# Two graph attention layers on one core: h formed for two graphs per product, items in pairs of one layer

## The chip, the cores and the metric

The kernel runs on 1 core of one Trainium2 chip. The metric is the device time in microseconds of that core, as the median of several executions. Beside them one execution was taken by the hardware profiler; all rows below are from its trace. Engines are TensorE (PE, with its weight loads as PEld), VectorE (DVE), ScalarE (ACT), GpSimd (POOL) and SyncE (SP), which issues all transfers.

## What is computed

32 graphs of 256 nodes with 256 features go through two layers of masked attention with a residual and a layer norm. One layer, for every graph b:

```python
Q = x @ Wq; K = x @ Wk; V = x @ Wv
sc = jnp.einsum('bld,bmd->blm', Q, K) * scale
mask = adj == 0
sc = jnp.where(mask, -jnp.inf, sc)
sc = jnp.where(all_inf, 0.0, sc)          # rows without a neighbour
w = jax.nn.softmax(sc, axis=-1)
out = jnp.einsum('blm,bmd->bld', w, V)
y = x + out @ Wo + bo
return layer_norm(y, gamma, beta)
```

The second layer takes the first one's output and the same adj.

## The kernel before

The weights are folded once at the start: A = Wq Wk^T (scaled) and C = Wv Wo, for each layer. For an item (layer, graph) the kernel then forms h = A^T x^T, the scores x h and the values x C, in one product of 512 columns whose moving operand is h beside C (tiles hc_hi and hc_lo), the softmax, its transpose, and the product with the values. Every f32 operand is split into a high and a low half (suffixes _hi and _lo), and a product is three: low by high, high by low, high by high. ScalarE makes the high halves, VectorE the low ones of h, of the transposed softmax (pt) and of the values (v), and GpSimd the low half of x (xt_lo), mostly.

64 items are worked in ORDER, one a slot. The order of every engine's work is written by hand: each engine has a function slot(k, turn) that issues, in program order, its part of the items k + 1, k, k − 1, k − 2 and k − 3. Semaphores count items. Before, in the steady part, items of layer 0 and of layer 1 alternate: (0, b), (1, b − 3), (0, b + 1), ... The loop body has 8 slots.

In slot k, for item k, the engines do this:

- TensorE: h of item k + 1 (project, 12 products of 256 columns into ps_h), transposes of the softmax of k − 1 (ps_pt), scores and values of k (12 of 512 columns into ps_sv, in two halves c), and the product of pt and v of k − 1 (into ps_o or ps_xt).
- VectorE: residual of k − 2 (y and its mean), hc_lo, pt_lo, in slots of layer 0 the mask from adj (make_mask), then for each half c of the scores a reciprocal and the masking with its row maximum, the centring of k − 2, v_lo, and, when item k − 3 is of layer 0, the block transpose of its output (blocks).
- ScalarE: hc_hi, pt_hi, the squares of k − 2, exp and v_hi for both halves, and the normalising of k − 2; the high half of x of item k + 2 stands at the head of a slot for layer 0, and behind the squares for layer 1.
- GpSimd: add of beta for k − 3 (x_mid in layer 0, x_out in layer 1), var and rstd of k − 2 (deviation), x_bias of k, and xt_lo of k + 2: ahead of var for layer 0, behind rstd for layer 1.
- SP: loads of xt_in, x_in and adj for the graph four on, the bounce of blocks through DRAM and back (xt_mid, which is x transposed for layer 1), and the stores of x_out.

Graphs in TURNED go to layer 1 by blocks, bounce and xt_mid; the others (UNTURNED) are transposed by TensorE. x_out is a single tile: GpSimd's add of beta in layer 1 waits on the semaphore stored until the store of the one before has landed. ps_h is one bank of PSUM.

Of the kernel before, what the change touches and what calls it, by code (L numbers as in the profile page):

```python
# [26 lines left out]
F32 = mybir.dt.float32  # L27
F32R = mybir.dt.float32r
# [5 lines left out]
P = 128  # L34
# [9 lines left out]
class Item:  # L44


    def __init__(self, layer, n, b, n2, n4, b4, round, mask, turned, b2, due):
        self.layer, self.n, self.b = layer, n, b
        self.turned, self.b2, self.due = turned, b2, due
        self.n2, self.n4, self.b4, self.round = n2, n4, b4, round  # L50
# [12 lines left out]
def gnn_two_layers(nc, x, x_t, adj, weights, out):  # L63
# [6 lines left out]
    FIRST, BODY = 10, 8  # L70
# [3 lines left out]
               for k in range(FIRST - 4, FIRST + BODY + 2) for t in range(TURNS))  # L74

    SPARE, SPARE_MASK = (0, B - 5), 4
    LAST = ITEMS - 1
    QUADS, QUAD = 4, 32
    TURNED = range(3, B - 3)
    IN_PLACE = range(5, 56)  # L80
    ON_SCALAR = [*IN_PLACE, *range(ITEMS - 5, ITEMS - 2)]
    EARLY = POS[0, B - 2]
# [4 lines left out]
    def item(k, turn):  # L87

        if not 0 <= k < ITEMS:
            return None  # L90
        layer, b = ORDER[k]
        return Item(layer, n=turn * BODY + k, b=turn * (BODY // 2) + b, n2=k % 2, n4=k % 4, b4=b % 4,
                    round=turn + b // 4, mask=SPARE_MASK if b in SPARE and isinstance(turn, int) else b % 4,
# [3 lines left out]
    def wait_items(eng, sem, it, lag=0):  # L97
# [3 lines left out]
        eng.wait_ge(sem, it.n + (1 - lag))  # L101

# [10 lines left out]
    with ExitStack() as ctx:  # L113
# [17 lines left out]
        hc_hi = [[sb(f"hc_hi{l}{i}", [P, DC, 2, L], F32R) for i in range(2)] for l in range(LAYERS)]  # L131
        hc_lo = [[sb(f"hc_lo{l}{i}", [P, DC, 2, L], F32R) for i in range(2)] for l in range(LAYERS)]
# [9 lines left out]
        mask = [sb(f"mask{i}", [P, LC, L], BF16) for i in range(5)]  # L142
# [8 lines left out]
        xt_hi = [sb(f"xt_hi{i}", [P, DC, L], F32R) for i in range(4)]  # L151
        xt_lo = [sb(f"xt_lo{i}", [P, DC, L], F32R) for i in range(4)]
# [25 lines left out]
        A_READY, C_READY, COPIED = (2, 5), (3, 6), (4, 7)  # L178
# [4 lines left out]
        last_pt_hi, last_pt_lo = xt_hi[(LAST - 1) % 4], xt_lo[(LAST - 1) % 4]  # L183
# [68 lines left out]
        def _(sp):  # L252
# [43 lines left out]
            def slot(k, turn):  # L296
                old = item(k - 2, turn)
                if old is not None and old.layer == 0 and ORDER[k - 2][1] + 4 < B:
                    wait_items(sp, xt_lo_done, old)
# [644 lines left out]
```

## Time and profile before

| | us |
|---|---|
| median of 3 runs (417.09 to 419.12) | 418.3 |
| the profiled execution | 417.69 |
| its span, first to last instruction | 415.9 |
| TensorE busy in the span | 404.8 |
| VectorE busy | 351.7 |
| ScalarE busy | 320.0 |
| GpSimd busy | 308.6 |

The mean granted clock of TensorE was 0.994. A busy TensorE is not a fast one: the products are pipelined, and a row's duration (0.28 us for 256 columns) is longer than the distance to the next row's start. The pace is read from starts. A wait of another engine costs nothing unless TensorE waits in the end.

### The profile page before, as it was taken

How to read it: one execution, taken by the hardware profiler on the slowest of the kernel's cores; microseconds unless marked ns; L12 is line 12 of the kernel's file. 1: busy time of each engine (PE TensorE's matmuls, PEld its weight loads, DVE VectorE, ACT ScalarE, POOL GpSimd, SP SyncE). 2: the span in 40 equal slices, each digit the busy share in tenths (PEclk: the TensorE clock that was granted, in tenths of full speed). 3: DMA queues.
4: the chain of work that ended last, by engine and by line, in shares of the span. 5: the costliest groups of instructions: out<-in, count | busy, mean ns of one | idle time of the engine just before them, and what ended most of it. 6: DMA issues, size and time to landing. Idle time of an engine off the chain costs nothing.

```text
span 415.9 us, 9357 instructions
## 1 busy us (share of the span) xinstructions
PE 404.8 (97%) x2642; PEld 369.3 (89%) x2642; DVE 351.7 (85%) x1168; ACT 320.0 (77%) x949; POOL 308.6 (74%) x327
## 2 busy tenths in 40 slices
PE   7999998999999999999999999999999999999993
PEld 6998987999999999999999999999999999999983
DVE  1579888798888889898888989888898988898887
ACT  3567667787888888888888888988888798776774
POOL 1556787778877777887777888777788887878654
PEclk9999999999999999999999999999999999999997
DMA  8953203253244444333344432434443344220012
GB/s 252 329 177 123 82 28 127 77 151 101 87 145 134 144 151 142 111 102 124 126 151 151 134 110 100 136 126 151 151 128 110 100 144 128 78 76 27 1 33 95
DMA packets 55384, 50.37 MB, mean 121 GB/s; under 512 B 3136, under 2 KB 52032, under 8 KB 55360
## 3 DMA queue, kind: packets, MB, share of 16 engines
q1 hardware_dynamic: 55360, 50.08, 38.0%
q8 instruction: 11, 0.18, 0.2%
q14 instruction: 13, 0.11, 0.1%
HBM read 34.87 MB, written 15.20 MB: 120 GB/s over the span
## 4 chain that ended last, share of the span: by engine, by line
PE 86%; DVE 6%; ACT 3%; issue 2%; DMA 1%; POOL 1%; SPq 0%; POOLq 0%; DVEq 0%
PE ps_sv L438 39%; PE ps_h L349 20%; PE ps_o L349 11%; PE ps_xt L349 9%; PE ps_pt L333 6%; DMA xt_in<-in_x_t_dram 1%; ACT prob L590 1%; ACT square L547 1%; DVE mask L775 1%; DVE y L713 1%; PE ps_xt L333 1%; ACT v_hi L597 1%; DVE v_lo L656 1%; DVE blocks L768 1%; DVE centred L676 1%
## 5 line engine op out<-in xcount | busy, mean ns | idle before, releaser
L438 PE MATMUL ps_sv<-hc_hi,xt_lo 128*128 128x512 f32 x252 | 103.4, 410 | 0.0
L590 ACT ACTIVATE prob<-ps_sv,neg_max 128x256 f32<-128x256 f32 x128 | 60.9, 476 | 53.9 <-DVE neg_max L701 52.7
L438 PE MATMUL ps_sv<-hc_hi,xt_hi 128*128 128x512 f32 x252 | 99.2, 394 | 0.0
L438 PE MATMUL ps_sv<-hc_lo,xt_hi 128*128 128x512 f32 x252 | 99.0, 393 | 0.0
L349 PE MATMUL ps_h<-xt_hi,a_lo 128*128 128x256 f32 x248 | 71.4, 288 | 0.5 <-POOL xt_lo L832 0.5
L349 PE MATMUL ps_h<-xt_hi,a_hi 128*128 128x256 f32 x248 | 70.1, 283 | 0.0
L349 PE MATMUL ps_h<-xt_lo,a_hi 128*128 128x256 f32 x248 | 70.1, 283 | 0.0
L656 DVE TENSOR_TENSOR v_lo<-ps_sv,v_hi 128x512 fp32r<-128x512 f32 x64 | 44.2, 691 | 23.6 <-ACT v_hi L597 23.5
L849 POOL TENSOR_TENSOR x_mid<-normal,beta 128x512 f32<-128x512 f32 x32 | 41.3, 1292 | 25.7 <-ACT normal L556 25.1
L438 PEld LDWEIGHTS ps_sv<-hc_hi,xt_hi 128*128 128x128 f32 x252 | 47.3, 188 | 10.1
L438 PEld LDWEIGHTS ps_sv<-hc_lo,xt_hi 128*128 128x128 f32 x252 | 47.5, 189 | 8.6
L438 PEld LDWEIGHTS ps_sv<-hc_hi,xt_lo 128*128 128x128 f32 x252 | 47.5, 188 | 8.3
L701 DVE CUSTOM_DVE_ANT_0 ps_sv<-ps_sv,mask 128x256 f32<-128x256 f32 x128 | 52.7, 414 | 0.0
L835 POOL TENSOR_TENSOR xt_lo<-xt_in,xt_hi 128x512 fp32r<-128x512 f32 x31 | 40.5, 1305 | 16.3 <-ACT xt_hi L540 16.3
L871 POOL TENSOR_TENSOR var_eps<-square_sum,d_eps 128x2 f32<-128x2 f32 x64 | 20.3, 317 | 40.7 <-ACT square L547 40.7
L556 ACT ACTIVATE normal<-centred,rstd 128x256 f32<-128x256 f32 x108 | 49.4, 512 | 1.1 <-issue 0.5
L873 POOL TENSOR_TENSOR rstd<-var_eps,minus_half 128x2 f32<-128x2 f32 x64 | 46.2, 722 | 5.0
L524 ACT ACTIVATE hc_hi<-ps_h 128x512 fp32r<-128x512 f32 x62 | 37.1, 598 | 15.2 <-PE ps_h L349 13.9
L597 ACT ACTIVATE v_hi<-ps_sv 128x256 fp32r<-128x256 f32 x128 | 48.5, 379 | 0.0
L349 PEld LDWEIGHTS ps_h<-xt_hi,a_lo 128*128 128x128 f32 x248 | 47.4, 191 | 0.7 <-POOL xt_lo L832 0.7
L349 PEld LDWEIGHTS ps_h<-xt_lo,a_hi 128*128 128x128 f32 x248 | 47.5, 191 | 0.0
L349 PEld LDWEIGHTS ps_h<-xt_hi,a_hi 128*128 128x128 f32 x248 | 47.4, 191 | 0.0
(134 smaller groups left out, 1170.1 us busy)
## 6 DMA issues: line engine op xcount, KB each, us to landing
xt_in<-in_x_t_dram SPq DMA_DIRECT2D x32, 256.0 KB, 3.7
adj_in<-in_adj_dram SPq DMA_DIRECT2D x32, 256.0 KB, 4.8
x_in<-in_x_dram SPq DMA_DIRECT2D x32, 256.0 KB, 4.6
out_dram<-x_out SPq DMA_DIRECT2D x30, 256.0 KB, 4.7
bounce<-blocks SPq DMA_DIRECT2D x26, 256.0 KB, 2.0
xt_mid<-bounce SPq DMA_DIRECT2D x26, 256.0 KB, 2.8
w_WqT<-in_L_WqT_dram SPq DMA_DIRECT2D x2, 256.0 KB, 4.2
w_WkT<-in_L_WkT_dram SPq DMA_DIRECT2D x2, 256.0 KB, 4.7
```

What stands on the lines that cost most here:

```text
L333: last = nc.tensor.transpose(dst[:, f, r * P:(r + 1) * P], src[:, r, f * P:(f + 1) * P], ident[:])
L349: last = nc.tensor.matmul(dst, h[:, f, rows], g[:, f, :], start=(i == 0), stop=(i == len(terms) - 1))
L438: last = nc.tensor.matmul(ps_sv[it.n2][:, c, :, :], u[:, f, rows], w[:, f, :, :], start=(i == 0), stop=(i == len(terms) - 1))
L524: nc.scalar.activation(dst, src, ACT.Copy).then_inc(done, 1)
L556: last = nc.scalar.activation(normal[it.n2][:, c, :], centred[it.n2][:, c, :], ACT.Identity, scale=rstd[it.n2][:, c:c + 1])
L590: last = nc.scalar.activation(prob[:, c, :], ps_sv[it.n2][:, c, 0, :], ACT.Exp, scale=-1.0, bias=neg_max[it.n2][:, c:c + 1], accum_out=row ...
L597: last = nc.scalar.activation(v_hi[it.n2][:, c, :], ps_sv[it.n2][:, c, 1, :], ACT.Copy)
L656: nc.vector.tensor_tensor(dst, src, hi.bitcast(F32), ALU.subtract).then_inc(done, 1)
L701: nc.vector.tensor_tensor_reduce(out=ps_sv[it.n2][:, c, 0, :], in0=ps_sv[it.n2][:, c, 0, :], in1=mask[it.mask][:, c, :], scale=1.0, scalar ...
L835: nc.gpsimd.tensor_tensor(xt_lo[it.n4][:], xt_in[it.b4][:], xt_hi[it.n4][:].bitcast(F32), ALU.subtract).then_inc(xt_lo_done, 1)
L849: nc.gpsimd.tensor_tensor(x_mid[it.b4][:], normal[it.n2][:], per_row(beta[0]), ALU.add).then_inc(mid_done, 1)
L873: nc.gpsimd.tensor_tensor(rstd[it.n2][:], var_eps[it.n2][:], minus_half[:], ALU.pow).then_inc(rstd_done, 1)
```

## The change

Items come in pairs of one layer: (0, b), (0, b + 1), (1, b − 4), (1, b − 3), and the loop body has 16 slots. Items 8 to 59 are PAIRED. For them h is formed for two graphs at a time: in slot k, TensorE makes half the rows of h of a whole pair, 6 products of 512 columns whose moving operand is x of both graphs (project_pair). Item n of a pair stands for the half n % 2: the first half is made in slot n − 2, the second in the next slot, and both are needed by the scores of either graph. hc_hi and hc_lo hold h of both graphs and C between them in one tile per layer, so the scores of an even item read slots 0 and 2 of it, those of an odd item 1 and 2, and the second copy of C and the instructions that made it fall away.

xt_hi and xt_lo get eight buffers instead of four, and x of a paired item is halved four slots ahead instead of two. From slot 7 on, and in slot 5, both halves of x stand behind the squares and behind rstd for both layers (late_x). The mask of an odd layer-0 item stays in the middle of its slot; that of an even one is made at the end of the slot two ahead, into eight buffers instead of five. Centring is always behind the masking of the second half. SP loads xt_in two slots earlier in its order. TURNED is graphs 4 to 29 instead of 3 to 28, ON_SCALAR (items normalised by ScalarE) 7 to 61.

```diff
-    order = [(0, b) for b in range(5)] + [(1, 0), (1, 1)]
-    for b in range(5, graphs - 1):
-        order += [(0, b), (1, b - 3)]
-    return order[:-1] + [(0, graphs - 1)] + [(1, b) for b in range(graphs - 5, graphs)]
+    order = [(0, b) for b in range(6)] + [(1, 0), (1, 1)]
+    for b in range(6, graphs, 2):
+        order += [(0, b), (0, b + 1), (1, b - 4), (1, b - 3)]
+    return order + [(1, b) for b in range(graphs - 4, graphs)]
...
+    PAIRED = range(8, 60)
...
+    def next_x(k):
+
+        if k < 5:
+            return [k + 2]
+        if k in (5, 6):
+            return [k + 2, 8] if k == 5 else [9, 10]
+        if k + 4 in PAIRED:
+            return [k + 4]
+        return [k + 2] if PAIRED.stop <= k + 2 < ITEMS else []
+
+    def late_x(k):
+
+        return k == PAIRED.start - 3 or k >= PAIRED.start - 1
+
+    def next_h(k):
+
+        if k < PAIRED.start - 1 or PAIRED.stop <= k + 1 < ITEMS:
+            return k + 1
+        return k + 2 if k + 2 in PAIRED else None
...
+            def project_pair(it, r):
+
+                wait_items(pe, xt_lo_done, it, lag=r - 1)
+                wait_items(pe, h_lo_done, it, lag=1)
+                rows, first = slice(r * P, (r + 1) * P), it.n8 - r
+                terms = [(a, xt, f) for f in range(DC)
+                         for a, xt in ((a_lo, xt_hi_all), (a_hi, xt_lo_all), (a_hi, xt_hi_all))]
+                for i, (a, xt, f) in enumerate(terms):
+                    last = nc.tensor.matmul(ps_h[:], a[it.layer][:, f, rows], xt[:, first:first + 2, f, :],
+                                            start=(i == 0), stop=(i == len(terms) - 1))
+                last.then_inc(h_psum, 1)
...
-                        last = nc.tensor.matmul(ps_sv[it.n2][:, c, :, :], u[:, f, rows], w[:, f, :, :],
+                        last = nc.tensor.matmul(ps_sv[it.n2][:, c, :, :], u[:, f, rows], w[:, f, H_AND_C[it.n2], :],
...
-                if it.layer == 0 and k > 0:
+                if it.layer == 0 and k > 0 and not (k in PAIRED and k % 2 == 0):
                     make_mask(it)
...
+                if k % 2 == 0 and k + 2 in PAIRED and ORDER[k + 2][0] == 0:
+                    make_mask(item(k + 2, turn))
...
-                early = later is not None and (later.layer == 0 or later.turned and k >= EARLY)
-                if early:
-                    if k + 1 in UNTURNED:
-                        wait_items(pool, xt_lo_done, later, lag=1)
-                    low_half_of_x(later)
+                for n in next_x(k):
+                    if ORDER[n][0] == 0 and not late_x(k):
+                        low_half_of_next_x(n, turn)
                 if old is not None:
                     deviation(old)
-                if later is not None and later.turned and not early:
-                    low_half_of_x(later)
+                for n in next_x(k):
+                    if ORDER[n][0] == 1 and n not in UNTURNED or ORDER[n][0] == 0 and late_x(k):
+                        low_half_of_next_x(n, turn)
```

GpSimd's instructions, in a slot of layer 0 in the loop, before. A row is a line of the kernel, the instruction, what it writes and what it reads, and its shape; ISA and REGISTER_ALU rows set up waits.

```order
L854 TENSOR_TENSOR x_out<-normal,beta 128x512
L101 REGISTER_ALU
L835 TENSOR_TENSOR xt_lo<-xt_in,xt_hi 128x512
L101 REGISTER_ALU
L871 TENSOR_TENSOR var_eps<-square_sum,d_eps 128x2
L873 TENSOR_TENSOR rstd<-var_eps,minus_half 128x2
L860 ISA
L865 TENSOR_TENSOR x_bias<-x_in,bo 128x512
```

And after, in the slot of an odd item of layer 0:

```order
L904 TENSOR_TENSOR x_out<-normal,beta 128x512
L100 REGISTER_ALU
L921 TENSOR_TENSOR var_eps<-square_sum,d_eps 128x2
L923 TENSOR_TENSOR rstd<-var_eps,minus_half 128x2
L100 REGISTER_ALU
L878 TENSOR_TENSOR xt_lo<-xt_in,xt_hi 128x512
L910 ISA
L915 TENSOR_TENSOR x_bias<-x_in,bo 128x512
```

The low half of x of layer 0 has moved from ahead of var and rstd to behind them.

VectorE's instructions at the end of a slot of layer 1 and the beginning of the next, before:

```order
L676 SCALAR_TENSOR_TENSOR centred<-ps_o,neg_mean,gamma 128x256 x2
L656 TENSOR_TENSOR v_lo<-ps_sv,v_hi 128x512
L765 REGISTER_ALU
L768 STREAM_TRANSPOSE blocks<-x_mid 128x4x4x32
L713 SCALAR_TENSOR_TENSOR ps_xt,y_sum<-ps_xt,row_inv,x_bias 128x256 x2
L723 TENSOR_SCALAR neg_mean<-y_sum 128x1 x2
```

And after, at the end of the slot of an even item of layer 1:

```order
L719 SCALAR_TENSOR_TENSOR centred<-ps_o,neg_mean,gamma 128x256 x2
L699 TENSOR_TENSOR v_lo<-ps_sv,v_hi 128x512
L818 TENSOR_SCALAR mask<-adj_in 128x512
L756 SCALAR_TENSOR_TENSOR ps_xt,y_sum<-ps_xt,row_inv,x_bias 128x256 x2
L766 TENSOR_SCALAR neg_mean<-y_sum 128x1 x2
```

A mask stands there now; blocks stands at the end of the next two slots.

SP's transfers in the loop, before, from one bounce to the next store:

```order
L308 DMA bounce<-blocks 128x512
L314 DMA xt_mid<-bounce 128x4x128
L101 REGISTER_ALU
L254 ISA
L254 DMA xt_in<-in_x_t_dram 128x2x256
L254 DMA x_in<-in_x_dram 128x2x256
L303 REGISTER_ALU
L254 DMA adj_in<-in_adj_dram 128x2x256
L311 ISA
L311 DMA out_dram<-x_out 128x2x256
```

And after, from the second bounce of a period to the second of its two stores:

```order
L333 DMA bounce<-blocks 128x512
L339 DMA xt_mid<-bounce 128x4x128
L100 REGISTER_ALU
L278 ISA
L278 DMA xt_in<-in_x_t_dram 128x2x256
L336 ISA
L336 DMA out_dram<-x_out 128x2x256
L278 DMA x_in<-in_x_dram 128x2x256
L328 REGISTER_ALU
L278 DMA adj_in<-in_adj_dram 128x2x256
L336 ISA
L336 DMA out_dram<-x_out 128x2x256
```

The two stores of a period follow each other with one slot between them, and the first stands behind bounce, xt_mid and xt_in.

## Rows read from the trace of the kernel before

**Rows 1.** The page: span, busy us by engine, granted clock in 40 slices.

```profile
span 415.9 us, 9357 instructions
...
PE 404.8 (97%) x2642; PEld 369.3 (89%) x2642; DVE 351.7 (85%) x1168; ACT 320.0 (77%) x949; POOL 308.6 (74%) x327
...
PEclk9999999999999999999999999999999999999997
```

**Rows 2.** Chain that ended last, in time order: start us, us, what.

```profile
71.14 1.70 PE ps_h L349 x12
...
85.46 2.76 PE ps_sv L438 x12
...
89.66 1.44 PE ps_h L349 x12
...
95.73 1.48 PE ps_h L349 x12
...
353.60 2.76 PE ps_sv L438 x12
```

**Rows 3.** Timeline of TensorE, h's first product: start us, us, instruction, shape.

```profile
205.32 0.33 PE L349 MATMUL ps_h<-xt_hi,a_lo 128*128 128x256 f32 x1
```

**Rows 4.** Timeline of VectorE, two slots; idle before it in brackets.

```profile
200.55 0.48 DVE L713 SCALAR_TENSOR_TENSOR ps_o<-ps_o,row_inv,x_bias 128x256 f32<-128x256 f32 x1
...
204.09 0.16 DVE L697 RECIPROCAL row_inv<-row_sum 128x1 f32<-128x1 f32 x1 [0.69 <-PE ps_sv L438]
...
206.16 1.13 DVE L768 STREAM_TRANSPOSE blocks<-x_mid 128x512 f32<-128x512 f32 x1
207.20 0.46 DVE L713 SCALAR_TENSOR_TENSOR ps_xt<-ps_xt,row_inv,x_bias 128x256 f32<-128x256 f32 x1
...
209.49 0.42 DVE L775 TENSOR_SCALAR mask<-adj_in 128x512 bf16<-128x512 int32 x1
```

**Rows 5.** Timeline of ScalarE, the first square of the same two slots.

```profile
201.86 0.48 ACT L547 ACTIVATE square<-ps_o,neg_mean 128x256 f32<-128x256 f32 x1
...
208.41 0.47 ACT L547 ACTIVATE square<-ps_xt,neg_mean 128x256 f32<-128x256 f32 x1 [0.32 <-DVE neg_mean L723]
```

**Rows 6.** Timeline of GpSimd, the same two slots.

```profile
202.96 0.20 POOL L871 TENSOR_TENSOR var_eps<-square_sum,d_eps 128x2 f32<-128x2 f32 x1 [0.89 <-ACT square L547]
...
203.91 1.29 POOL L832 TENSOR_TENSOR xt_lo<-xt_mid,xt_hi 128x512 fp32r<-128x512 f32 x1
205.16 1.29 POOL L865 TENSOR_TENSOR x_bias<-x_mid,bo 128x512 f32<-128x512 f32 x1
...
209.51 0.45 POOL L871 TENSOR_TENSOR var_eps<-square_sum,d_eps 128x2 f32<-128x2 f32 x1 [0.34 <-ACT square L547]
210.03 0.70 POOL L873 TENSOR_TENSOR rstd<-var_eps,minus_half 128x2 f32<-128x2 f32 x1
```

**Rows 7.** Timeline of VectorE in the head.

```profile
61.39 1.25 DVE L775 TENSOR_SCALAR mask<-adj_in 128x512 bf16<-128x512 int32 x1
...
66.56 0.45 DVE L713 SCALAR_TENSOR_TENSOR ps_o<-ps_o,row_inv,x_bias 128x256 f32<-128x256 f32 x1
```

**Rows 8.** Timeline of GpSimd in the head.

```profile
61.06 1.30 POOL L835 TENSOR_TENSOR xt_lo<-xt_in,xt_hi 128x512 fp32r<-128x512 f32 x1
```

**Rows 9.** Timeline of TensorE in the head: transposes of two slots that follow each other.

```profile
65.00 0.60 PE L333 MATMUL ps_pt<-ident,prob 128*128 128x128 f32 x4
...
72.68 0.60 PE L333 MATMUL ps_pt<-ident,prob 128*128 128x128 f32 x4
```

**Rows 10.** Groups by line and form: count, then busy us, mean ns, idle before.

```profile
L650 DVE CAST hc_lo<-hc_lo 128x512 fp32r<-128x512 f32 x2 | 2.3, 1146 | 0.0
```

**Rows 11.** Timeline of SP's queue: start us, us to issue.

```profile
207.31 0.35 SPq L308 DMA_DIRECT2D bounce<-blocks  x1
...
209.96 0.38 SPq L254 DMA_DIRECT2D xt_in<-in_x_t_dram  x1
```

**Rows 12.** Transfers issued from 205 to 218 us: KB, us to landing.

```profile
x_in<-in_x_dram SPq DMA_DIRECT2D x1, 256.0 KB, 4.5
```

More of the change, by code:

```diff
@@ L91, in item @@
         layer, b = ORDER[k]
[L92 to L93 removed]
+        return Item(layer, n=turn * BODY + k, b=turn * (BODY // 2) + b, n2=k % 2, n8=k % 8, b4=b % 4,
+                    round=turn * 2 + b // 4, mask=b % 8,
                     turned=b in TURNED, b2=(b - TURNED.start) % 2,
@@ L141, in gnn_two_layers @@
         adj_in = [sb(f"adj_in{i}", [P, LC, L], I32) for i in range(4)]
-        mask = [sb(f"mask{i}", [P, LC, L], BF16) for i in range(5)]
+        mask = [sb(f"mask{i}", [P, LC, L], BF16) for i in range(8)]
         x_mid = [sb(f"x_mid{i}", [P, LC, D]) for i in range(4)]
@@ L296, in slot @@
             def slot(k, turn):
-                old = item(k - 2, turn)
+                it, old = item(k, turn), item(k - 2, turn)
+                if it.layer == 0 and ORDER[k][1] + 4 < B:
+                    wait_items(sp, xt_lo_done, it)
+                    load(xt_in[it.b4], xt_rows[it.b + 4], xt_loaded[it.b4])
                 if old is not None and old.layer == 0 and ORDER[k - 2][1] + 4 < B:
-                    wait_items(sp, xt_lo_done, old)
-                    load(xt_in[old.b4], xt_rows[old.b + 4], xt_loaded[old.b4])
                     wait_items(sp, x_bias_done, old)
@@ L452, in slot @@
                     combine_weights(1, 1)
-                if later is not None and later.layer == 1 and not later.turned:
-                    if k + 2 == POS[1, 0]:
-                        pe.wait_ge(w_lo_done, A_READY[1])
-                    if k + 2 == UNTURNED[TURNED.start]:
-                        pe.wait_ge(centred_done, IN_PLACE.stop)
-                        pe.wait_ge(square_done, IN_PLACE.stop)
-                    pe.wait_ge(mid_done, later.b + 1)
-                    transpose4(ps_xt, x_mid[later.b4]).then_inc(xt_psum, 1)
+                for n in next_x(k):
+                    if n in UNTURNED:
+                        transpose_mid(item(n, turn), n)
                 if k > 0:
@@ L464, in slot @@
                     first_values()
+                if k == PAIRED.start - 2:
+                    project_pair(item(PAIRED.start, 0), 0)
                 if k == LAST:
@@ L566, in slot @@
             def slot(k, turn):
-                it, before, after, later, old, added = (item(k + d, turn) for d in (0, -1, 1, 2, -2, -4))
-                if later is not None and (later.layer == 0 or later.turned and k >= EARLY):
-                    high_half_of_x(later)
-                if after is not None:
-                    high_half_of_h(after, k + 1)
-                if k == 0:
-                    copy_c(0)
+                it, before, old, added = (item(k + d, turn) for d in (0, -1, -2, -4))
+                for n in next_x(k):
+                    if ORDER[n][0] == 0 and not late_x(k):
+                        high_half_of_x(item(n, turn))
+                if next_h(k) is not None:
+                    high_half_of_h(item(next_h(k), turn), next_h(k))
                 if before is not None:
@@ L580, in slot @@
                     square_rows(old, k - 2, 1).then_inc(square_done, 1)
-                if later is not None and later.layer == 1 and not (later.turned and k >= EARLY):
-                    high_half_of_x(later)
+                for n in next_x(k):
+                    if ORDER[n][0] == 1 or late_x(k):
+                        high_half_of_x(item(n, turn))
                 if k == 2:
@@ L598, in slot @@
                 last.then_inc(v_hi_done, 1)
+                if k == PAIRED.start - 2:
+                    high_half_of_h(item(PAIRED.start, 0), PAIRED.start)
                 if k == LAST:
```

153 lines of the change are left out of this document (85 added, 68 removed).

## The prediction

> **What bounds the kernel now.** I read the page's busy shares first, then the chain of work that ended last in order of time, then two slots in the middle engine by engine, then the one place in the head where TensorE stands still. TensorE is busy for 97% of the span and VectorE for 85% [rows 1]. The chain shows what that means: the scores of one item follow those of the next at a steady pace, 44 slots from 85.46 to 353.60, so 268.14 / 44 = 6.094 us a slot, TensorE without a gap, at the granted clock of 9 tenths or more, its upper level of 2.4 GHz [rows 1, 2]. A term that is to count must shorten TensorE's stream or make TensorE wait.
>
> It is nearer to waiting than the shares tell. In every second slot the product for h takes 1.48 us instead of 1.44 [rows 2]. The reason is in the slot that ends at 205.32: GpSimd's xt_lo of the next layer-1 item starts at 203.91, ends at 205.20, and TensorE's first h product is at 205.32 [rows 3, 6]. GpSimd gets there by a chain: residual on VectorE (200.55), squares on ScalarE (201.86), var (202.96), rstd, xt_lo [rows 4 to 6]. So the low half of x behind rstd arrives 0.04 us late even in the slots in which VectorE is early. In the other slots VectorE is late: blocks (206.16, 1.13 us) pushes the residual to 207.20, which is 1.88 after the slot's start at 205.32, where the early slot has 200.55 − 199.23 = 1.32 (199.23 is 205.32 less one slot) [rows 3, 4]. There the x of layer 0 is halved ahead of rstd, and it doesn't matter.
>
> **The product in pairs.** The 12 products of 256 columns take 1.44 us, the 12 of 512 columns of a score 2.76 [rows 2]. An item's half of a pair is six of 512, 1.38. That is 0.06 an item, 52 paired items, −3.1 us, all of it on TensorE. The strided moving operand is not in the trace; between nothing and all of the gain lost, I take nothing lost, since scores and h read words of the same type.
>
> By the Trainium skill, TensorE: Matmul & The Clock Gate, Back-to-back issue gap, a lone product takes N / 2.4 + 2.5 ns, 109 and 216 ns, so a pair would save 0.03 us and 26 pairs 0.8 us. The rows have 120 and 230 ns a product, and the saving of 3.1 goes by them; with the page's figure the forecast would be 2.3 us higher.
>
> **The copies of C** that fall away are two of 1.15 us on VectorE in the head, and two on ScalarE [rows 10]. I cost them at nothing, bounds −1.1 and 0: TensorE combines weights and transposes there meanwhile.
>
> **x of layer 0 behind squares and rstd.** Call the four slots of the new period A (layer 0, even graph), B (layer 0, odd), C (layer 1, even), D (layer 1, odd). x is now halved four slots ahead, but the first half product of a pair reads both graphs. So the x of an odd item, made in B or D, is needed at the start of the very next slot. Blocks stands at the end of D and of A. VectorE is set right again in each slot by the wait for the second score half (204.09, idle 0.69 before it), so two in a row don't add up, but the residual of A and of B is late as at 207.20 now [rows 4].
>
> In B the chain is then: start + 1.88 residual; squares 1.21 later (208.41), var at 209.51, rstd at 210.03 for 0.70, so 3.53 from residual to rstd done; xt_lo 1.29; 0.12 to the product: 6.82 [rows 4 to 6]. var takes 0.45 there, not 0.20, because the mask of this slot runs at the same moment (209.49); that stays so. TensorE's new slot is 6.094 − 0.06 − 0.02 = 6.01, so it waits 0.80. The kernel has made this run once already, in its head: residual at 66.56, and the product that waited for xt_lo at 71.14, 4.58 later without a mask in the way [rows 2, 7]. By that the wait is 1.88 + 4.58 − 6.01 = 0.45, with the 0.25 of the mask 0.70. I take 0.7, bounds 0.45 and 0.9. It happens at the start of C, after x of the layer-0 odd items 13, 17, ... 57: 12 times, **+8.4 us**. Behind the waiting product stand the transposes and scores of C, so all of it is lost time.
>
> **The mask of the even layer-0 item** now ends slot C, behind v_lo: 2.07 after the second score half's row (204.09 to 206.16), which is 6.9 after the start. GpSimd is then in x_bias. What a mask does beside a large GpSimd operation the head shows: begun at 61.39 inside an xt_lo that ran from 61.06 to 62.36, it took 1.25 instead of 0.42 and ended 0.28 after it [rows 4, 7, 8]. So the residual of D comes when x_bias is done. How late is that? x_out is one buffer, and two layer-1 items now follow each other, so the add of beta in C, for the odd one, waits for the store of the even one, added in B. That store stands on SP behind bounce and xt_mid of A's blocks. From A's start: blocks done 7.9, bounce 8.0, xt_in 2.65 later (207.31 to 209.96), store about 0.5 after that, 11.15; third in its burst, as x_in, 4.5 to landing: 15.65 [rows 11, 12]. Then x_out 1.25, var and rstd 0.95 (202.96 to 203.91), xt_lo 1.25, x_bias 1.3: 20.4, mask done 20.7 [rows 6]. D starts at 2 × 6.01 + 0.7 + 6.01 = 18.7, so the residual is at 2.0. Squares can't start before 201.86 − 199.23 = 2.63 in any case, 1.21 after a residual at 1.42 [rows 4, 5]. So xt_lo is 0.55 later than now, and TensorE 0.06 and 0.04 nearer: a wait of 0.65 at the start of A. If the store lands in time, x_bias ends about 0.5 earlier, and the wait is 0.1. Upper bound, the store 0.4 later: 1.0. I take 0.5, 12 times, **+6.0 us**. The waits of 0.04 that the kernel has now, 23 h products of about 1.48 between 83 and 352 us, are replaced by these: **−0.9 us**.
>
> **Head and tail.** The first turned item's wait, 72.68 − 65.00 − 6.09 = 1.6 us, goes, since the first turned x now has four slots [rows 9]. In its place x of (0,7) stands behind two x_bias on GpSimd in slot 6, where half a product waits for it; I take the same 1.6, bounds 0 and 2.4. The number of transposes of x_mid and the tail's chain don't change. SP loads xt_in two slots earlier in its order, and that only frees it.
>
> **Sum.** 417.69 (the profiled execution, 1.8 around a span of 415.9) − 3.1 − 0.9 + 8.4 + 6.0 = 428.1. That execution is 0.6 under the median of the runs, 418.3, so 428.7 as a median.
>
> **Rivals.** (1) Only the wait at C is real, and the store lands in time: 12 × (0.7 + 0.1) = 9.6 instead of 14.4, 423.9. For it: a store second in its burst would land sooner; against it, SP's order. (2) VectorE becomes the bound: a residual at 2.0 in D puts pt_lo within 0.1 of the product that reads it, so TensorE waits inside slots too: 434 and more. (3) The other side: x is in time. If B's residual starts by 1.1 after the slot's start, xt_lo is done before TensorE turns to it, and what is left is −3.1 − 0.9, with the head's 1.6 at most: 412.7 to 414.3 as a median. It needs VectorE to finish blocks 0.8 earlier than it does in 206.16 to 207.20, and the wait at 204.09 speaks against that. (4) The change doesn't do what it says: the product of 512 strided columns takes as long as two of 256, and x is in time, with 0.1 left at each C: 418.3 − 0.9 + 1.2 = 418.6.
>
> **How the numbers follow.** Forecast 0.46, rival 1 0.25, rival 2 0.11, rival 3 0.09, rival 4 0.09. The bounds of the forecast reach from 12 × 0.55 − 4.0 − 1.6 (419.3 as a median) to 12 × 1.9 − 4.0 + 0.8 (437.9). The range 419 to 434 leaves out rival 3, part of rival 4 and the end of rival 2. Half a per cent, 2.1 us, is about what a measurement of this kernel can tell from no change: faster 0.09, same 0.09, slower 0.82.
>
> **What will show it.** In the changed kernel's list of waits TensorE's h products wait for GpSimd's xt_lo of xt_in some 12 times, 0.7 each, and for that of xt_mid some 12 times, 0.1 to 0.65. The h products of a slot take 1.38. Masks at the end of C take about 1 us and not 0.42. If TensorE has no such waits, the step on VectorE's lateness in B is wrong; if only the first kind is there, the step on the store is.

## The result and the profile after

The changed kernel takes 435.42 us (median of 4 runs, 434.63 to 435.61), the kernel before 417.69 on the same chip: a ratio of 1.042, 95% interval 1.038 to 1.045. It is slower by 17.7 us. The forecast was 428.7 with a range of 419 to 434: the direction was right, the size was outside the range. The profiled execution took 435.41 us around a span of 433.6.

The page after, as [rows 1]: span, busy us by engine, the granted clock, the chain that ended last.

```profile
span 433.6 us, 8533 instructions
...
PE 408.6 (94%) x2330; PEld 352.9 (81%) x2330; DVE 356.0 (82%) x1166; ACT 318.9 (74%) x949; POOL 302.2 (70%) x326
...
PEclk9999969999999999999999999999999999999999
...
PE 53%; DVE 20%; POOL 9%; issue 8%; ACT 8%; DMA 1%; DVEq 1%; POOLq 0%; SPq 0%; ACTq 0%
```

TensorE has fallen from 97% to 94% of the span, and only 53% of the chain is its own: the rest runs through VectorE, ScalarE and GpSimd. One slice of the clock stands at 6 instead of 9. What TensorE waits for, after (the view of waits: total us, times, longest):

```profile
PE ps_h L425 <- POOL xt_lo L878: 6.7, 12, 0.7
PE ps_xt L358 <- POOL xt_lo L878: 5.1, 1, 5.1
PE ps_o L374 <- DVE pt_lo L699: 1.8, 2, 1.5
...
PE ps_h L425 <- POOL xt_lo L875: 0.7, 2, 0.4
```

The first line is the twelve waits at the start of C, for x of an odd layer-0 graph (L878 is xt_lo of xt_in). The last is what was to come twelve times at the start of A (L875 is xt_lo of xt_mid), and came twice. The second and third were not in the forecast: one wait of 5.1 us in the head, and one of 1.5 in the middle.

**Where the 17.7 us are.** The scores of item 10 start at 79.1 us in the kernel before and at 88.2 after: 9.1 are lost in the head. From there to the last item's scores it is 322.65 against 331.26: 8.6 more. What follows takes 14.1 in both.

**The steady part.** The chain of waits after, in order of time, from one B to the next D (start us, us, what), as [rows 2]:

```profile
261.28 0.45 POOL var_eps L921
261.81 0.10 POOL rstd L923
261.90 0.57 issue
262.47 1.30 POOL xt_lo L878
263.81 1.65 PE ps_h L425 x6
265.47 0.44 PE ps_pt L358 x4
265.90 2.77 PE ps_sv L483 x12
268.68 1.43 PE ps_xt L374 x12
270.11 1.39 PE ps_h L425 x6
```

C starts at 263.81, right behind xt_lo, and its first half product takes 1.65 where the next one takes 1.39. So such a slot costs an idle time of 0.55 and a slow start of 0.26, 0.8 together: the starts of the scores show 6.79 to 6.87 us for it, and 6.00 to 6.07 for the three others. A period of four takes 24.95 us (from one such start at 288.78 to the next at 313.73), before 4 x 6.094 = 24.38.

From the scores of item 10 on, the balance is: 11 slots of C at 0.8 more, +8.8; two waits at A, +1.2; one slot of 8.58 instead of 6.83, +1.75; 47 slots shorter by 0.06, −2.8; the last six slots −0.3, where the 1.8 of work done earlier come back and 1.5 go to two waits in slots 58 and 59. That is 8.65, and 8.61 were measured.

**The head.** Timeline of TensorE after, in slots 5 to 7, the products of pt and v left out:

```profile
51.65 0.60 PE L358 MATMUL ps_pt<-ident,prob 128*128 128x128 f32 x4
...
57.38 1.11 PE L358 MATMUL ps_xt<-ident,x_mid 128*128 128x128 f32 x4 [5.13 <-POOL xt_lo L878]
58.14 0.78 PE L483 MATMUL ps_sv<-hc_hi,xt_lo 128*128 128x512 f32 x1
58.72 0.63 PE L483 MATMUL ps_sv<-hc_lo,xt_hi 128*128 128x512 f32 x1
59.14 0.63 PE L483 MATMUL ps_sv<-hc_hi,xt_hi 128*128 128x512 f32 x1
...
63.51 0.39 PE L425 MATMUL ps_h<-xt_lo,a_hi 128*128 128x512 f32 x1
63.74 0.39 PE L425 MATMUL ps_h<-xt_hi,a_hi 128*128 128x512 f32 x1
```

And GpSimd there, in front of the xt_lo for which TensorE waits:

```profile
49.17 1.29 POOL L878 TENSOR_TENSOR xt_lo<-xt_in,xt_hi 128x512 fp32r<-128x512 f32 x1 [0.46 <-DVE xt_lo L699]
51.28 1.04 POOL L945 TENSOR_TENSOR normal<-centred,rstd 128x512 f32<-128x512 f32 x1 [0.82 <-DVE centred L719]
52.40 1.27 POOL L899 TENSOR_TENSOR x_mid<-normal,beta 128x512 f32<-128x512 f32 x1
53.63 1.26 POOL L915 TENSOR_TENSOR x_bias<-x_in,bo 128x512 f32<-128x512 f32 x1
54.85 1.25 POOL L915 TENSOR_TENSOR x_bias<-x_mid,bo 128x512 f32<-128x512 f32 x1
56.07 1.26 POOL L878 TENSOR_TENSOR xt_lo<-xt_in,xt_hi 128x512 fp32r<-128x512 f32 x1
```

Four large operations stand between the x of item 8 and that of item 9. The transposes of x_mid for item 10 wait for xt_lo of item 9, because the semaphore counts items in order (transpose_mid waits on xt_lo_done with lag 1), and they stand ahead of the scores of item 6. So a whole slot of TensorE waits there. Then its products follow each other at 0.43 us (58.72, 59.14) and not at 0.23 (63.51, 63.74). By stretches (us; busy us of PE, PEld, DVE, ACT, POOL with counts; granted clock; DMA share and GB/s):

```profile
50.00:57.00 7.00, 2.25 (x20) 2.01 (x18) 3.95 (x11) 3.00 (x10) 6.10 (x6) 0.95 0.23 71
57.00:63.20 6.20, 5.82 (x16) 4.76 (x17) 1.10 (x4) 1.44 (x4) 1.17 (x3) 0.51 0.11 38
63.20:69.00 5.80, 5.67 (x35) 4.86 (x35) 5.31 (x15) 2.35 (x7) 2.78 (x3) 1.00 0.00 0
```

The granted clock is 0.51 while the scores of item 6 run, the level of 1.2 GHz, after TensorE has stood still for 5.13 us; before and after it is at the level of 2.4 GHz. The scores take 5.13 us (58.14 to 63.27) instead of 2.76, the four transposes ahead of them 0.76 instead of 0.36: 2.8 us. The head's 9.1 are thus 5.1 of idle time, 2.8 of the lower clock, 1.8 of work that only stands earlier (a half product of 1.39 and a transpose of 0.43), 1.5 at the first C (7.57 us: 1.1 at xt_lo and 0.4 at pt_lo), less the 1.6 of [rows 9], which did go, and less 0.5 by which TensorE's first products of x came earlier in this execution (7.66 us for 8.13). The 2.8 are this execution's: in the traces of the six kernels below that keep the wait of 5.1 us, the same scores take 3.8 to 5.3 us.

### The profile page after: what moved, and what is told of

Read it like the earlier page. It is cut to its first block, busy times and chain, and to the rows that moved or that the text cites. A ratio compares the mean times of both kernels' runs of the same rounds, so it can differ in the third digit from the quotient of the medians.

```text
span 433.6 us, 8533 instructions
## 1 busy us (share of the span) xinstructions
PE 408.6 (94%) x2330; PEld 352.9 (81%) x2330; DVE 356.0 (82%) x1166; ACT 318.9 (74%) x949; POOL 302.2 (70%) x326
## 4 chain that ended last, share of the span: by engine, by line
PE 53%; DVE 20%; POOL 9%; issue 8%; ACT 8%; DMA 1%; DVEq 1%; POOLq 0%; SPq 0%; ACTq 0%
PE ps_sv L483 25%; PE ps_h L425 11%; DVE blocks L811 5%; PE ps_o L374 4%; POOL xt_lo L878 4%; PE ps_pt L358 4%; PE ps_xt L374 4%; PE ps_h L374 3%; DVE ps_xt L756 3%; ACT square L596 3%; ACT prob L638 3%; DVE ps_sv L744 2%; DVE centred L719 2%; ACT v_hi L645 2%; DVE ps_o L756 2%
## 5 line engine op out<-in xcount | busy, mean ns | idle before, releaser
L483 PE MATMUL ps_sv<-hc_hi,xt_lo 128*128 128x512 f32 x252 | 105.6, 419 | 0.0
L921 POOL TENSOR_TENSOR var_eps<-square_sum,d_eps 128x2 f32<-128x2 f32 x64 | 16.2, 254 | 66.0 <-ACT square L596 65.9
L878 POOL TENSOR_TENSOR xt_lo<-xt_in,xt_hi 128x512 fp32r<-128x512 f32 x31 | 40.4, 1302 | 16.4 <-ACT xt_hi L586 15.9
L904 POOL TENSOR_TENSOR x_out<-normal,beta 128x512 f32<-128x512 f32 x30 | 38.8, 1294 | 17.6 <-DMA out_dram<-x_out 9.0
L425 PE MATMUL ps_h<-xt_hi,a_lo 128*128 128x512 f32 x104 | 42.9, 413 | 7.5 <-POOL xt_lo L878 6.7
L699 DVE TENSOR_TENSOR hc_lo<-ps_h,hc_hi 128x512 fp32r<-128x512 f32 x62 | 42.4, 684 | 8.4 <-ACT hc_hi L570 8.4
L923 POOL TENSOR_TENSOR rstd<-var_eps,minus_half 128x2 f32<-128x2 f32 x64 | 45.3, 708 | 5.0
L740 DVE RECIPROCAL row_inv<-row_sum 128x1 f32<-128x1 f32 x126 | 20.2, 160 | 34.0 <-PE ps_sv L483 31.3
L374 PE MATMUL ps_o<-v_hi,pt_lo 128*128 128x256 f32 x148 | 42.1, 285 | 1.8 <-DVE pt_lo L699 1.8
L699 DVE TENSOR_TENSOR pt_lo<-ps_pt,pt_hi 128x512 fp32r<-128x512 f32 x63 | 42.9, 681 | 0.6 <-ACT pt_hi L570 0.6
```

What stands on the lines that cost most here:

```text
L374: last = nc.tensor.matmul(dst, h[:, f, rows], g[:, f, :], start=(i == 0), stop=(i == len(terms) - 1))
L425: last = nc.tensor.matmul(ps_h[:], a[it.layer][:, f, rows], xt[:, first:first + 2, f, :], start=(i == 0), stop=(i == len(terms) - 1))
L483: last = nc.tensor.matmul(ps_sv[it.n2][:, c, :, :], u[:, f, rows], w[:, f, H_AND_C[it.n2], :], start=(i == 0), stop=(i == len(terms) - 1))
L699: nc.vector.tensor_tensor(dst, src, hi.bitcast(F32), ALU.subtract).then_inc(done, 1)
L878: nc.gpsimd.tensor_tensor(xt_lo[it.n8][:], xt_in[it.b4][:], xt_hi[it.n8][:].bitcast(F32), ALU.subtract).then_inc(xt_lo_done, 1)
L904: nc.gpsimd.tensor_tensor(x_out[:], normal[it.n2][:], per_row(beta[1]), ALU.add).then_inc(out_done, 1)
```

## Experiments

Each kernel is the changed one with the edit shown; "before" is the unchanged kernel on the same chip in the same batch (417.3 to 417.8 us).

| edit | us (median) | ratio to before, 95% interval |
|---|---|---|
| none (the change) | 435.42 | 1.042 (1.038 to 1.045) |
| early_x | 427.56 | 1.025 (1.022 to 1.029) |
| head_9early | 429.80 | 1.029 (1.027 to 1.031) |
| early_x_head | 421.60 | 1.011 (1.009 to 1.012) |
| straight | 433.33 | 1.039 (1.037 to 1.040) |
| loop_shifted | 436.10 | 1.043 (1.041 to 1.045) |
| two_x_out | 433.93 | 1.041 (1.036 to 1.045) |
| mask_mid | 439.77 | 1.054 (1.052 to 1.056) |
| blocks_in_b | 431.62 | 1.033 (1.031 to 1.034) |
| all_mended | 416.78 | 0.998 (0.997 to 0.999) |
| all_mended_256 | 417.80 | 1.000 (0.999 to 1.001) |
| all_mended_mask_in_d | 415.11 | 0.994 (0.992 to 0.995) |
| mask_in_d_256 | 417.42 | 1.001 (1.000 to 1.002) |

### x of layer 0 ahead of the squares again (early_x)

```diff
-        return k == PAIRED.start - 3 or k >= PAIRED.start - 1
+        return k == PAIRED.start - 3
```

> x of layer 0 of the paired items is halved ahead of the squares and of rstd again, as in the kernel before; all else is the changed kernel. Theory: the 12 waits of about 0.7 us at the start of the slots of even layer-1 items come from x behind squares and rstd alone, so 435.4 - 8.4 = 427.0 us, and no h product waits for xt_lo of xt_in in the loop. Rival: VectorE is late in these slots anyway, and TensorE meets it a little later (at pt_lo or at h_lo): 431 us or more, with new waits of TensorE for VectorE.

427.56 us, 7.9 less; 427.0 were expected. In the list of TensorE's waits the line of 12 waits for xt_lo L878 is gone, and no wait for VectorE took its place in the loop; the slots of C take 6.04 us. The waits at C come from where x of layer 0 stands. That the time came out so near is partly chance. By the slots of the profiled execution C gives 10.3 us (the first 1.5, eleven 0.8) and a shorter spell of the low clock in the head 1.3; some 2.0 come back at A (6.07 to 6.18 in most periods, but 7.26, 6.51 and 6.93 in three) and 0.9 in the tail. GpSimd's add of beta waits 23.6 us for stores there, 9.0 in the changed kernel: a slot C that is 0.8 shorter leaves the store less time.

### x of item 9 one slot earlier (head_9early, and both edits: early_x_head)

```diff
-            return [k + 2, 8] if k == 5 else [9, 10]
+            return [k + 2, 8, 9] if k == 5 else [10]
```

> x of item 9, graph (0, 7), is halved in slot 5 instead of slot 6; all else is the changed kernel. Theory: the 5.1 us in which TensorE stands still in slot 6 are GpSimd's two x_bias, x_mid and normal ahead of that xt_lo, and the granted clock falls because TensorE stood still; both go, 5.1 + 2.2: 428.1 us, with the scores of item 6 at 2.75 us. Rival 1: the clock falls in this stretch whatever TensorE does: 430.3 us. Rival 2: GpSimd's row of work is the limit and the wait moves to the next slot's transposes of x_mid, now 1.3 us later: 433 us or more.

> Both of the edits before: x of layer 0 ahead of the squares, and x of item 9 in slot 5. Theory: the two gains are independent, 435.4 - 8.4 - 7.3 = 419.7 us, within 1 us. Rival: they share a part, above 422 us.

The wait of 5.1 us is gone, and the clock's fall with it, as the stretch shows in which the first kernel had 0.51 (columns as above):

```profile
57.00:63.00 6.00, 4.96 (x30) 4.20 (x30) 5.03 (x15) 3.15 (x10) 4.95 (x6) 1.00 0.31 83
```

The scores of item 10 start at 80.8 instead of 88.2, 7.4 earlier (7.3 expected), with a new wait of 1.0 for hc_lo already taken off. Rival 1 falls. But the median is only 5.6 lower, since some 3 us are lost in the tail. GpSimd there, in head_9early:

```profile
379.07 1.28 POOL L915 TENSOR_TENSOR x_bias<-x_in,bo 128x512 f32<-128x512 f32 x1
383.91 1.30 POOL L904 TENSOR_TENSOR x_out<-normal,beta 128x512 f32<-128x512 f32 x1 [3.55 <-DMA out_dram<-x_out]
```

And TensorE behind it:

```profile
387.43 0.58 PE L374 MATMUL ps_h<-xt_hi,a_lo 128*128 128x256 f32 x1 [2.26 <-POOL xt_lo L875]
```

The add of beta waits 3.55 us for the store before it, xt_lo of item 60 stands behind that add, and TensorE waits 2.26 us where it waits 0.6 in the changed kernel. The transfer issued at 378.12 landed some 5.8 us later; in the changed kernel, issued at 386.20, it held nobody up at 389.52. Why it takes longer in one kernel than in the other is open. In the kernel with two tiles for x_out and the other edits (all_mended, below) TensorE waits 0.6 there. With both edits the kernel takes 421.60, 1.9 more than the sum, between the theory and the rival, and a wait of 2.1 us in the tail is in its trace too.

### The loop written out, and the loop four slots later (straight, loop_shifted)

```diff
-        with eng.Fori(0, TURNS) as turn:
+        for turn in range(TURNS):
```

> The loop is written out, so no engine jumps back; all else is the changed kernel. Theory: the 1.62 us in which VectorE waits for nothing that the profile shows, at 209.09 us, is its jump back to the loop's start, and TensorE's wait of 1.5 us behind it goes: 435.4 - 1.6 = 433.8 us, and the four slots there take 25.0 us and not 26.7. Rival: it isn't the jump but something at this place or the amount of code: 435.4 us or more.

```diff
-    FIRST, BODY = 13, 16
+    FIRST, BODY = 17, 16
```

> The loop starts and ends four slots later (slots 17 to 48 in two turns); all else is the changed kernel. In VectorE's program the loop's body is 297 instructions, from the 209th to the 506th, and now from the 273rd to the 570th; in the kernel before it was 153, from the 160th to the 313th. Theory 1: VectorE's stall of 1.62 us at the jump back comes from where the loop lies in the program: as far into the third block of 256 as the loop before was into the second, the stall goes, 433.7 us. By the Trainium skill (Runtime: NRT & Kernel Launch, Instruction fetch mechanics) an engine holds two blocks of 256 instructions and a jump to a block that it doesn't hold waits for it. Theory 2: a body of 297 instructions is too long wherever it lies: the stall of 1.6 us stays, 435.4 us, and stands four slots later, at about 234 us.

The slot of 8.58 us lies where the loop's first turn ends. VectorE there in the changed kernel, its last instruction in the loop and the first behind the jump:

```profile
206.35 1.12 DVE L811 STREAM_TRANSPOSE blocks<-x_mid 128x512 f32<-128x512 f32 x1
209.09 0.49 DVE L756 SCALAR_TENSOR_TENSOR ps_xt<-ps_xt,row_inv,x_bias 128x256 f32<-128x256 f32 x1 [1.62 <-issue]
```

TensorE's wait for pt_lo behind it:

```profile
211.73 0.36 PE L374 MATMUL ps_o<-v_hi,pt_lo 128*128 128x256 f32 x1 [1.52 <-DVE pt_lo L699]
```

Written out, the kernel has no such row, the slot takes 6.80, and the time falls by 2.1 us (1.6 expected), 1.78 of them in this slot. So it is the jump. With the loop shifted the time is 436.10 and the wait stands four slots later (236.87 us, 1.45): of the two theories of that run the second fits, and a shift by four slots does not help. By the Trainium skill (Runtime: NRT & Kernel Launch, Instruction fetch mechanics), a taken jump out of the instructions at hand costs a fetch. The traces agree in that the stall stands at the jump and goes with it, and in that a packet of the instruction queue moves inside it. This is the line of the view of transfers from 206 to 208.8 us in the changed kernel:

```profile
q14 instruction: 1, 0.01, 1.1%
```

The packet starts at 206.98, 1.04 us behind VectorE's branch at 205.94; with the loop shifted it starts at 232.12, again 1.04 behind the branch. The trace does not say which engine it is for. In the kernel before no such packet moves from 126.8 to 322 us, over all its jumps. The trace has 396 rows of VectorE from one branch to the next here, and 206 in the kernel before, which has no such stall (the 297 and 153 of the expectation leave out rows that set registers or read accumulators); up to which length the jump is free, no run shows.

### Two buffers for x_out (two_x_out)

```diff
-        x_out = sb("x_out", [P, LC, D])
+        x_out = [sb(f"x_out{i}", [P, LC, D]) for i in range(2)]
...
-                    if not isinstance(it.b, int) or it.b > 0:
-                        pool.wait_ge(stored, it.b * DMA)
+                    if not isinstance(it.b, int) or it.b > 1:
+                        pool.wait_ge(stored[it.b2], it.due + DMA)
```

(and the stores on SP by the same two tiles and semaphores)

> x_out gets a second buffer, so GpSimd's add of beta in layer 1 waits for the store before the last one and not for the last; all else is the changed kernel. Theory (the trace of the changed kernel): of the waits at the start of the slots of even layer-0 items only two are there, 0.7 us together, since the stores land in about 3 us; these two go: 434.5 us, within 1. Rival (the step of the forecast): the store holds GpSimd, the mask and the residual up in every period, 0.5 us in 12 places: 429.4 us.

433.93, 1.5 less (0.9 expected, 6.0 by the forecast's step). The intervals of the two ratios overlap, so the trace decides: the two waits at A are gone (6.04 us for 6.70 and 6.58), the C waits remain. So those two waits are the store's. GpSimd's add of beta in C of the changed kernel shows why there are only two of them, in the second period and in a later one:

```profile
114.96 1.30 POOL L904 TENSOR_TENSOR x_out<-normal,beta 128x512 f32<-128x512 f32 x1 [1.86 <-DMA out_dram<-x_out]
290.56 1.29 POOL L904 TENSOR_TENSOR x_out<-normal,beta 128x512 f32<-128x512 f32 x1 [0.58 <-DMA out_dram<-x_out]
```

The stores for which they wait were issued at 110.65 and 287.29, so they landed some 4.3 and 3.3 us later. In the first two periods (4.8 and 4.3 us) D's residual starts 2.0 and 1.9 after D's first product, as the forecast had it, and A loses some 0.6. In the others the add waits 1.1 at most, var, which also needs the squares, is not later for it, and the residual starts 1.3 after D's first product. Why the first two stores took longer is open.

### The mask in the middle of its own slot (mask_mid)

```diff
-                if it.layer == 0 and k > 0 and not (k in PAIRED and k % 2 == 0):
+                if it.layer == 0 and k > 0:
                     make_mask(it)
...
-                if k % 2 == 0 and k + 2 in PAIRED and ORDER[k + 2][0] == 0:
-                    make_mask(item(k + 2, turn))
```

> The mask of the even layer-0 items of the pairs stands in the middle of its own slot again, not at the end of the slot two ahead; all else is the changed kernel. Theory: after the first two periods that mask takes under 0.6 us and delays no residual that TensorE waits for, so nothing is gained; in the new place VectorE has 0.7 us of waiting in hand: 435.4 us, within 1.5. Rival (the step of the forecast): the mask at the end of the slot costs 0.5 us in 12 places: 429.4 us. The other side: VectorE comes later to blocks and the next residual, and the 12 waits of 0.6 grow by the mask's 0.42: 440 us.

439.77, 4.4 more. My theory (no change) was wrong, and so was the forecast's step (6 less). It is the third case: VectorE comes later to blocks at the end of A and so to the residual of B, and the slots of C take 7.3 us instead of 6.83. What is late on VectorE in B is paid by TensorE at C in full.

### The odd graph's blocks behind B (blocks_in_b)

```diff
-                mid = item(k - 3, turn)
-                if mid is not None and mid.layer == 0 and mid.turned:
+                for d in (3, 4):
+                    mid = item(k - d, turn)
+                    if mid is None or mid.layer == 1 or not mid.turned or d != (4 if mid.b2 and k - d in PAIRED else 3):
+                        continue
                     dve.wait_ge(mid_done, mid.b + 1)
```

(and the same on SP for the bounce, which goes behind the store)

> Of the two block transposes of a period that of the odd graph stands at the end of slot B (layer 0, odd) and no longer at the end of A, with its bounce on SP one slot later, behind the store; x of layer 0 stays behind squares and rstd; all else is the changed kernel. Theory: TensorE waits at the start of C because blocks makes VectorE late for the residual of B. With the residual of B 1.1 us earlier xt_lo is ready in time; the late residual is now that of C, whose x is needed only two slots on. The slots of 6.83 us become 6.0, 12 x 0.8 = 9.6 us less, and up to 0.15 come back in each A: 426 to 428 us. Rival: VectorE is late in B for its own mask and scores, and x behind rstd cannot be in time: 433 us or more.

431.62, between theory and rival. The slots of C fall from 6.83 to 6.09: blocks at the end of A is indeed why VectorE is late in B. But the slots of A rise from 6.03 to 6.5, where TensorE now waits 11 times. The line of the view of waits that in the changed kernel had 0.7 us in 2 places:

```profile
PE ps_h L427 <- POOL xt_lo L879: 2.7, 11, 0.4
```

The reason stands on VectorE: the residual of C in that kernel, and then, at the end of C, the mask and the residual of D:

```profile
262.85 0.46 DVE L758 SCALAR_TENSOR_TENSOR ps_o<-ps_o,row_inv,x_bias 128x256 f32<-128x256 f32 x1
...
267.92 1.02 DVE L822 TENSOR_SCALAR mask<-adj_in 128x512 bf16<-128x512 int32 x1
268.86 0.48 DVE L758 SCALAR_TENSOR_TENSOR ps_xt<-ps_xt,row_inv,x_bias 128x256 f32<-128x256 f32 x1
```

and on GpSimd in the same slot:

```profile
262.29 1.30 POOL L908 TENSOR_TENSOR x_out<-normal,beta 128x512 f32<-128x512 f32 x1
...
267.35 1.30 POOL L919 TENSOR_TENSOR x_bias<-x_mid,bo 128x512 f32<-128x512 f32 x1
```

The mask lies beside x_bias, takes 1.02 us and ends 0.29 after it, and the residual of D is late by as much, 1.8 after D's first product (267.04). This half of the forecast's step on the mask is real. The other half is not what happens here: no store holds x_out up (262.29, no wait before it). x_bias is late because the edit puts blocks ahead of the residual of C, which starts 1.85 after C's first product (261.00), and squares, var, rstd, xt_lo and x_bias come behind it; in the changed kernel it starts 0.7 after. So the edit makes this wait itself, the theory that a late residual of C costs nothing was wrong, and that it is 0.47 a slot, near the forecast's 0.5, is chance. In the changed kernel VectorE has this at the same place:

```profile
270.78 0.58 DVE L818 TENSOR_SCALAR mask<-adj_in 128x512 bf16<-128x512 int32 x1
271.28 0.48 DVE L756 SCALAR_TENSOR_TENSOR ps_xt<-ps_xt,row_inv,x_bias 128x256 f32<-128x256 f32 x1
```

There x_bias is nearly done when the mask begins, the mask takes 0.58, and the residual of D starts 1.33 after D's first product at 269.95, not 2.0.

### All mended, and what the pair is worth

Five edits together: the two of early_x_head, the loop written out, two x_out buffers, and in slot 7 the half product for h behind the transposes.

```diff
-                project_next(k, turn)
+                if k != PAIRED.start - 1:
+                    project_next(k, turn)
...
+                if k == PAIRED.start - 1:
+                    project_next(k, turn)
                 if k > 0:
                     scores_and_values(it, k)
```

> Five edits on the changed kernel: x of layer 0 ahead of the squares; x of item 9 in slot 5; the loop written out; two x_out buffers; and in slot 7 TensorE's transposes ahead of the half product for h. From 421.6 us of the first two: 2.1 us for the loop as measured alone (435.4 - 433.3), 2.1 for the wait at item 60 behind a store, 1.2 for three waits of the same kind in the loop, 0.8 of the 1.04 us that the second half product of the first pair waits for hc_lo: 415.4 us, 2 us under the kernel before. Rival: the stores slow other transfers or the waits turn up elsewhere: 418 us or more.

416.78, 1.4 above what was expected and 0.2% under the kernel before. One slot of four still takes 6.17 us (the start of A), where the others take 6.00 to 6.04. Here neither C's wait nor the store's is left in the loop, so the mask beside x_bias by itself costs A 0.14 a slot at most. The same kernel with a half product of a pair in 12 products of 256 columns:

```diff
-                for i, (a, xt, f) in enumerate(terms):
-                    last = nc.tensor.matmul(ps_h[:], a[it.layer][:, f, rows], xt[:, first:first + 2, f, :],
-                                            start=(i == 0), stop=(i == len(terms) - 1))
+                for g in range(2):
+                    for i, (a, xt, f) in enumerate(terms):
+                        last = nc.tensor.matmul(ps_h[:, g], a[it.layer][:, f, rows], xt[:, first + g, f, :],
+                                                start=(i == 0), stop=(i == len(terms) - 1))
```

> The kernel with the five edits, but each half product of a pair as 12 products of 256 columns, six a graph, instead of 6 of 512; the order of everything else stays. Theory, by the rows (1.44 us against 1.39 measured for 6 of 512): 52 x 0.05 = 2.6 us longer than that kernel, 418.0 us if it takes 415.4. Rival 1, the figure of the Trainium skill (TensorE: Matmul & The Clock Gate, Back-to-back issue gap): 26 pairs x 0.03 = 0.8 us longer. Rival 2: TensorE isn't the bound in that kernel and nothing changes.

Only 1.0 us longer, near the 0.8 of rival 1; but its four slots take 6.11, 6.07, 6.07 and 6.08, against 6.17, 6.00, 6.04 and 6.00: the products of 512 columns save 0.03 to 0.08 in three slots, and in the fourth, A, the kernel that has them waits. So the pair was not seen whole. Then the mask went to the middle of D:

```diff
                     make_mask(it)
+                if k % 2 == 1 and k + 1 in PAIRED and ORDER[k + 1][0] == 0:
+                    make_mask(item(k + 1, turn))
                 mask_scores(it, before, 0)
...
-                if k % 2 == 0 and k + 2 in PAIRED and ORDER[k + 2][0] == 0:
-                    make_mask(item(k + 2, turn))
```

> The kernel with the five edits (416.8 us), with the mask of the even layer-0 item in the middle of slot D (layer 1, odd), between pt_lo and the masking of the first score half, instead of the end of C. Theory: in that kernel one slot of four takes 6.17 us where the others take 6.02, since the mask beside x_bias (0.71 us) holds up the residual of D and with it xt_lo for the next A. The residual comes 0.6 earlier, 12 x 0.14 = 1.7 us less: 415.1 us; in the middle of D VectorE has 0.46 us in hand for it. Rival: VectorE's lateness in D moves to the second score half and v_lo, and the time stays at 416.8 or above.

> The kernel with the five edits and the mask in slot D (415.1 us), with each half product of a pair as 12 products of 256 columns instead of 6 of 512. In that kernel no slot in the loop waits (6.00 to 6.09 us), so TensorE's saving should show whole. Theory, by the rows (0.06 an item, 52 items): 3.1 us longer, 418.2 us, with slots of 6.07. Rival, by the figure of the Trainium skill (TensorE: Matmul & The Clock Gate, Back-to-back issue gap): 0.8 us longer, 415.9 us.

415.11 us (415.1 expected), 0.6% under the kernel before, with slots of 6.00 to 6.09 and these lines as the longest that are left of TensorE's waits, in the head and the tail:

```profile
PE ps_sv L447 <- DVE xt_lo L703: 1.1, 1, 1.1
PE ps_xt L408 <- DVE warm L678: 1.0, 1, 1.0
PE ps_h L375 <- POOL xt_lo L879: 0.6, 1, 0.6
```

A's slots take 6.09 instead of 6.17, so some 0.08 a slot was the mask's, and the first of them 6.08 instead of 6.73. With products of 256 columns the ratio to before is 1.0009 instead of 0.9937, and 0.0072 x 417.4 = 3.0 us; the two intervals allow 2.0 to 4.0. The two ran on different chips, so the ratios count and not the medians. The slots of the two traces differ by 0.05 an item, 2.6 us for 52. The chains of the two kernels have this for a half product, first in 6 products:

```profile
180.05 1.39 PE ps_h L426 x6
```

and in 12:

```profile
181.33 1.44 PE ps_h L427 x12
```

## Why the prediction was wrong, point by point

- **The product in pairs, −3.1: right.** 1.39 against 1.44, and 2.6 to 3.0 us where next to nothing waits. By the Trainium skill (TensorE: Matmul & The Clock Gate, Back-to-back issue gap), with the gap of a lone product, 109 and 216 ns, it would have been 0.8 us, an estimate; this case's trace does not agree, the starts of these products being 0.12 and 0.23 us apart. That the first of the two comparisons came near that estimate was a wait in the other kernel, not the product.
- **The wait at C, +8.4: right**, in place, count and cause, and a little small: 12 waits of 0.8 are 9.6. The idle time is 0.55; the rest is the slow first product behind it (1.65 for 1.39), which was not counted.
- **The wait at A, +6.0: the step on the store was wrong.** The sum let the store land 4.5 us after its issue, by the row that was nearest, in every period. It did so in the first two (4.8 and 4.3), and there the residual of D and the wait came as forecast. In the others it landed after some 3.3 (4.0 at most), and of GpSimd's ten waits for it, 9.0 us in all, none but the first two reached TensorE: 1.2 us instead of 6.0. The forecast had this branch itself ("If the store lands in time, x_bias ends about 0.5 earlier, and the wait is 0.1"), and its sign for it, waits at C alone, is what the trace shows; the mask at the end of C takes 1.24 and 1.12 us in the first two periods and some 0.58 after them. The other half of the step, the mask beside x_bias, is real and small where the store is not late: some 0.08 a slot, by which A falls when the mask moves to D.
- **The head, net 0: wrong, and the largest miss.** "x of (0,7) stands behind two x_bias on GpSimd in slot 6, where half a product waits for it; I take the same 1.6": the two x_bias are there, but TensorE's first waiter is not the half product. It is the transposes for item 10, ahead of the scores, by a semaphore that counts items in order; and ahead of the two x_bias GpSimd has a normal that waits for VectorE, and x_mid. It came to 5.1, and 2.8 for the lower clock behind it, which no term had; head_9early moves the scores of item 10 by 7.4. The 1.8 of work done earlier come back at the end, but two waits there took 1.5 of it.
- **The jump back, +1.75: missing.** The description of the change gives the loop's new length, and the forecast made no term of it. The written-out kernel gives 2.1 back, 1.78 of it in this slot.
- **The rivals.** Rival 1 (only the wait at C is real) describes the loop best: 24.95 us for a period, where its terms give 4 x 6.01 + 0.8 = 24.84. Rival 2 (VectorE as the bound) did not come, though the time is in its region; rivals 3 and 4 are ruled out, by the waits at C and by the last pair of runs.

Set against the forecast's sum: −4.8 at A, +1.2 at C, +1.75 for the jump, +6.5 in the head (5.1 + 2.8 + 0.7 − 1.6 − 0.5), +1.5 at the end, and +0.9 for the product and the old waits, which gave some 3.1 together instead of 4.0. 428.1 + 7.05 = 435.15, and the profiled execution took 435.41. The misses partly cancel: what was left out or priced too low is 11.85, and the 4.8 too many at A hid part of it.

## What to carry to other kernels

A wait that hangs on a transfer is as sure as its landing time: here stores of one size landed 2.6 us after their issue in the median of the changed kernel, and 4.3 to 5.8 us where they held TensorE up; so price such a wait at both ends and say what decides between them. Where engines work in a ring, a wait gives time to what runs beside it, and taking it away brings others out (2.9 us of them in early_x), so price what is left after each one. Read the head by itself, slot by slot, with every wait of the program's order (also those by a count that runs through all items), since one stall there costs as much as a dozen small ones in the loop. A saving of 3 us in a stream of TensorE showed whole only in a kernel in which little else waits; compare it there.

## What the hardware showed that was not expected

- After 5.13 us without work TensorE ran its next twelve 512-column products at a granted clock of 0.51, 0.43 us apart instead of 0.23; after a wait of 2.26 us in the tail of head_9early it was 0.72 over this stretch (columns as above), the h products at 0.21 us of distance instead of 0.12:

```profile
385.00:391.00 6.00, 3.74 (x19) 3.56 (x18) 1.83 (x8) 1.93 (x7) 4.81 (x6) 0.72 0.13 44
```

- After the loop's waits of 0.6 the clock stayed at 1.00 (over 262 to 287 us in the changed kernel), yet the first product took 0.33 us where the others take 0.23.
- VectorE's jump back cost 1.62 us, once, in a loop of 396 of its rows, with a packet of the instruction queue inside the stall; in a loop of 206 rows it cost nothing that the trace shows.
- Centring from two SBUF tiles beside GpSimd's xt_lo in the head took 1.73 us for two instructions, where 0.87 is usual from PSUM; GpSimd's normal waited for it:

```profile
49.40 1.73 DVE L719 SCALAR_TENSOR_TENSOR centred<-y,neg_mean,gamma 128x256 f32<-128x256 f32 x2
```
